# Transformer block with two attentions: cross-attention maxima moved into the FF banks at the end of the step before

## The edit

For steps 3 to 7 (`early2`), the cross maxima are written into the two banks of the first FF product in place of `ps_f2`. Units 0 to 3 of eight are issued at the end of the step before, between its last FF products, together with the second tile of the self scores; 4 to 7 come at T = 1, 2 and 3. `output` comes behind unit 5, at T = 2. The projections of q and k move to T = 4, 5, 6, 8 and g = 3. The transposed row of the maxima moves from T = 7 to T = 4, the load of the Exp table stands before the last FF copy, and the four groups of `unread` products are gone from these steps. In every step, `ff1` of tile 2 is issued before the second repeat of the reciprocals and not behind the first output projection. At FF tiles 5 and 6 one maximum unit goes between a tile's first and second product.

```diff
+        EARLY2, EARLY2_REST, EARLY2_BANKS = 4, {1: (4,), 2: (5,), 3: (6, 7)}, (0, 0, 1, 0, 1, 0, 1, 0)
+        QK_SELF_EARLY, QK_CROSS_EARLY = {4: 0, 5: 1, 6: 2, 8: 3}, {3: 4}
+        def early2(i):
+            return 2 < i < B
         def max2_at(i):
-            return MAX2_AT_1 if i == 1 else MAX2_AT
+            return EARLY2_REST if early2(i) else MAX2_AT_1 if i == 1 else MAX2_AT
+        def mt2_at(i):
+            return 4 if early2(i) else MT2_AT
+        def row2_at(i):
+            return 5 if early2(i) else MT2_AT
+        def values_at(i):
+            return (4, 5, 7, 9) if early2(i) else (3, 5, 7, 9)
+        def max2_banks(i, u):
+            return [ps_ff1[EARLY2_BANKS[u]]] * 2 if early2(i) else ps_f2
         def ctx_at(i):
-            return 1 if i > 2 else 3
+            return 4 if early2(i) else 1 if i > 2 else 3
...
# GpSimd, step
                     rstd(2, i - 2)
+                    after_norm(2, i - 2)
                     add_bias(0, i)
...
# ScalarE, step, FF tile m
+                    if m == NM - 1 and early2(i + 1):
+                        load_table(ACT.Exp, exp_table, i + 1)
...
# TensorE, maxima2
                 if u == 0:
-                    if e < B - 1:
+                    if early:
+                        pe.wait_ge(ffp_done.sem, ffp_done.at(e - 2, NM - 1))
+                    elif e < B - 1:
...
+                if early and u == 1:
+                    pe.wait_ge(max2_red.sem, max2_red.at(e, 1))
+                if early and u == 2:
+                    pe.wait_ge(ffp_done.sem, ffp_done.at(e - 2))
-                if u >= 2 and e < B - 1:
+                if u >= 2 + early and e < B - 1:
                     pe.wait_ge(max2_red.sem, max2_red.at(e, u - 1))
...
# TensorE, attention
-                        if T in FILL_MAX2 and FFN in before_of(i) and SELF in on:
+                        if T in FILL_MAX2 and FFN in before_of(i) and SELF in on and not early2(i):
                             unread(FILL_MAX2[T], take_pv(0, 0, i, on, bank_of))
                         for u in max2_at(i).get(T, ()):
-                            maxima2(u, i - 1, on, ps_f2)
+                            maxima2(u, i - 1, on, max2_banks(i, u))
...
# TensorE, step
                 def tile(m):
                     if FFN in on:
                         ff1(m, i - 2, bank_of)
+                    if early2(i + 1) and m == NM - 1:
+                        maxima2(0, i, on, max2_banks(i + 1, 0))
                     if FFN in on and m > 1:
                         ff2(m - 2, i - 2, on)
...
                 pairs_maxima("v")
+                if FFN in on:
+                    ff1(2, i - 2, bank_of)
                 if CROSS in on:
                     spread_rec(1, i - 1, take(tab, ("rb", 1), i))
                 if SELF in on:
                     out_proj(0, i, take(tab, ("oproj", 0), i))
-                if i == B - 1:
+                if FFN in on:
                     ff2(0, i - 2, on)
-                else:
-                    tile(2)
...
                 for m in range(5, NM):
+                    if m in (5, 6) and QKV in on:
+                        first, second = MAX_AT[m]
+                        ff1(m, i - 2, bank_of)
+                        maxima1(first, i + 1, take(tab, ("max", first), i))
+                        ff2(m - 2, i - 2, on)
+                        maxima1(second, i + 1, take(tab, ("max", second), i))
+                        continue
...
+                if early2(i + 1):
+                    following = ring(streams_of(i + 1), on)
+                    maxima2(1, i, on, max2_banks(i + 1, 1))
+                    scores1(0, i + 1, take(tab, ("st", 0), i))
+                    ff2(NM - 2, i - 2, on)
+                    maxima2(2, i, on, max2_banks(i + 1, 2))
+                    scores1(1, i + 1, take(following, ("st", 1), i + 1))
+                    maxima2(3, i, on, max2_banks(i + 1, 3))
+                    ff2(NM - 1, i - 2, on)
+                    return
                 if FFN in on:
                     ff2(NM - 2, i - 2, on)
                 if QKV in on:
                     if FFN in on:
                         pe.wait_ge(ffp_done.sem, ffp_done.at(i - 2, NM - 1))
                         unread(FILL_MAX, ps_ff1[(NM - 2) % 2])
                     scores1(0, i + 1, take(tab, ("st", 0), i))
                 if FFN in on:
                     if QKV in on:
                         unread(FILL_FF, ps_ff1[(NM - 2) % 2])
                     ff2(NM - 1, i - 2, on)
...
# VectorE, attention
                         for u in max2_at(i).get(T, ()):
-                            reduce2(u, i - 1, ps_f2)
+                            reduce2(u, i - 1, max2_banks(i, u))
+                    if early2(i) and T == 2:
+                        output(i - 3)
...
# VectorE, step
-                if FFN in on:
+                if early2(i + 1):
+                    for u in range(1, EARLY2):
+                        reduce2(u, i, max2_banks(i + 1, u))
+                if FFN in on and not early2(i + 1):
                     output(i - 2)
```

More of the change, by code:

```diff
@@ L239, in xattn_block, with qk_at @@
         TAIL_REC, TAIL_PROJ = 4, 6
-        def qk_at(on):
+        def qk_at(on, i):
+            if early2(i):
+                return QK_SELF_EARLY, QK_CROSS_EARLY
             return (QK_SELF, QK_CROSS) if CROSS in on else (QK_FIRST, {})
@@ L911, in exps @@
                 for T in range(NT):
-                    if T == MT2_AT and CROSS in on:
+                    if T == row2_at(i) and CROSS in on:
                         max_row(1, i - 1, ps_f2[1])
@@ L1019, in step @@
                 if QKV in on:
-                    load_table(ACT.Exp, exp_table, i + 1)
+                    if not early2(i + 1):
+                        load_table(ACT.Exp, exp_table, i + 1)
                     exps1(0, i + 1, tab["st", 0][0])
@@ L1167, in qk @@
                 if m == 0:
-                    if CROSS in on:
+                    if CROSS in on and not early2(e - 1):
                         pe.wait_ge(max2_red.sem, max2_red.at(e - 2))
@@ L1225, in maxima2 @@
                 (T0, nt), h = MAX2_PAIRS[u // 2], u % 2
+                early = early2(e + 1)
                 if u == 0:
-                    if e < B - 1:
+                    if early:
+                        pe.wait_ge(ffp_done.sem, ffp_done.at(e - 2, NM - 1))
+                    elif e < B - 1:
                         pe.wait_ge(out_ready.sem, out_ready.at(e - 2))
@@ L1284, in take_pv @@
                 pe.wait_ge(ffp_done.sem, ffp_done.at(i - 3))
+                if early2(i):
+                    pe.wait_ge(max2_red.sem, max2_red.at(i - 1))
                 if QKV in on:
@@ L1420, in attention @@
                 for T in range(NT):
-                    if SELF in on and T:
+                    if SELF in on and T > early2(i):
                         scores1(T, i, take(tab, ("st", T), i))
                     if CROSS in on:
-                        if T in FILL_MAX2 and FFN in before_of(i) and SELF in on:
+                        if T in FILL_MAX2 and FFN in before_of(i) and SELF in on and not early2(i):
                             unread(FILL_MAX2[T], take_pv(0, 0, i, on, bank_of))
                         for u in max2_at(i).get(T, ()):
-                            maxima2(u, i - 1, on, ps_f2)
+                            maxima2(u, i - 1, on, max2_banks(i, u))
                     if i == 0 and T == 2:
                         bias_w1_columns()
-                    if T == MT2_AT and CROSS in on:
+                    if early2(i) and T == 4 and QKV in on:
+                        qk(0, i + 1, on)
+                    if T == mt2_at(i) and CROSS in on:
+                        pe.wait_ge(out_ready.sem, out_ready.at(i - 3))
                         max_turn(1, i - 1, ps_f2[1])
-                    if T in qk_at(on)[0] and QKV in on:
-                        qk(qk_at(on)[0][T], i + 1, on)
+                    if T in qk_at(on, i)[0] and QKV in on and not (early2(i) and T == 4):
+                        qk(qk_at(on, i)[0][T], i + 1, on)
                     if SELF in on and T == ctx_at(i):
                         ctx_turn(i, take_pv(0, 1, i, on, bank_of))
-                    if SELF in on and T % 2 and T > 1:
-                        values1(T // 2 - 1, i, take_pv(0, T // 2 - 1, i, on, bank_of))
+                    if SELF in on and T in values_at(i):
+                        g = values_at(i).index(T)
+                        values1(g, i, take_pv(0, g, i, on, bank_of))
                 if SELF in on and CROSS not in on:
@@ L1445, in attention @@
                         values1(NG - 1, i, take_pv(0, NG - 1, i, on, bank_of))
-                    if g in qk_at(on)[1] and QKV in on:
-                        qk(qk_at(on)[1][g], i + 1, on)
+                    if g in qk_at(on, i)[1] and QKV in on:
+                        qk(qk_at(on, i)[1][g], i + 1, on)
                     if g == TR3_AT and FFN in on and SELF in on:
@@ L1613, in step @@
```

(21 more changed lines are left out.)

## The program it belongs to

```python
h1 = _ln(x, n1_g, n1_b)
x = _attn(h1, h1, q1, k1, v1, o1_w, o1_b, heads) + x
h2 = _ln(x, n2_g, n2_b)
x = _attn(h2, context, q2, k2, v2, o2_w, o2_b, heads) + x
h3 = _ln(x, n3_g, n3_b)
proj = h3 @ ff_w1 + ff_b1
a, g = jnp.split(proj, 2, axis=-1)
ff = a * jax.nn.gelu(g, approximate=False) @ ff_w2 + ff_b2
return ff + x
```

## Baseline

| | |
|---|---|
| Time before, median of 3 runs | 673.29 us (673.24 to 674.04) |
| The profiled execution's own time | 673.37 us |
| Its span, slowest core | 671.8 us (cores: 666.1 to 671.8) |
| TensorE products busy | 592.6 us, 88% |
| VectorE busy | 450.8 us, 67% |
| ScalarE busy | 315.8 us, 47% |
| GpSimd busy | 182.9 us, 27% |
| Mean granted TensorE clock, dies 0 and 1 | 0.943, 0.940 |

### Its profile

The page is one execution under the profiler, slowest core; times in us unless marked ns, Lnnn a source line. Parts: engine busy times, 40 slices in busy tenths (PEclk is TensorE's granted clock), DMA queues, the critical chain, the costliest instruction groups (busy, mean ns, idle before and its releaser), DMA issues.

```text
span 671.8 us, 17478 instructions; the slowest of 8 cores (666.1 to 671.8 us)
## 1 busy us (share of the span) xinstructions
PE 592.6 (88%) x5964; PEld 419.3 (62%) x5964; DVE 450.8 (67%) x969; ACT 315.8 (47%) x473; POOL 182.9 (27%) x188
## 2 busy tenths in 40 slices
PE   4857975695789999999999999999999998999997
PEld 4623533353446776677657775677567846886886
DVE  3898868468777775778577757776777666644421
ACT  0236545454465237633663356434752385346332
POOL 5054046004421313141223113222313131323332
PEclk9957877596889999999999999999999999999999
DMA  8950030133104111411123111301041102011000
GB/s 239 334 179 6 33 82 21 35 76 84 49 9 110 31 30 47 97 43 31 47 68 72 32 45 28 94 21 38 21 111 30 36 22 61 1 33 46 1 20 21
DMA packets 36901, 40.02 MB, mean 60 GB/s; under 512 B 10584, under 2 KB 31616, under 8 KB 36432
## 3 DMA queue, kind: packets, MB, share of 16 engines
q1 hardware_dynamic: 34800, 29.73, 16.7%
q10 hardware_dynamic: 2016, 9.18, 4.3%
HBM read 16.50 MB, written 2.62 MB: 28 GB/s over the span
## 4 chain that ended last, share of the span: by engine, by line
PE 64%; DVE 19%; issue 9%; ACT 4%; DMA 2%; DVEq 1%; POOL 1%; SPq 0%; ACTq 0%; POOLq 0%
PE ps L1152 35%; PE ps L1408 9%; PE ps L1299 5%; DVE m_q L2038 5%; PE ps L1311 3%; PE ps L1145 3%; PE ps L1217 2%; PE ps L1260 2%; ACT probs L870 2%; PE ps L1271 2%; DMA probs<-in_v 2%; DVE o_c L2070 1%; DVE m_q L2047 1%; DVE xhat L1951 1%; PE ps L1241 1%
## 5 line engine op out<-in xcount | busy, mean ns | idle before, releaser
L1152 PE MATMUL ps<-ah,w 128*128 128x256 f16 x960 | 153.2, 273 | 1.4 <-DVE ah L1963 0.7
L624 POOL TENSOR_TENSOR ff_l<-ff_g,ff_h 128x256 fp32r<-128x256 f32 x80 | 58.7, 734 | 245.6 <-ACT ff_h L906 245.4
L1152 PEld LDWEIGHTS ps<-ah,w 128*128 128x128 f16 x960 | 93.8, 98 | 21.8 <-issue 9.8
L870 ACT ACTIVATE probs<-ps,sc 128x1024 f32<-128x1024 f32 x80 | 85.7, 1110 | 42.8 <-PE ps L1260 42.6
L2038 DVE TENSOR_REDUCE m_q<-ps 128x4 f32<-128x1024 f32 x80 | 95.5, 1217 | 12.7 <-PE ps L1217 11.7
L1152 PE MATMUL ps<-al,w 128*128 128x256 f16 x320 | 87.2, 272 | 0.0
L906 ACT ACTIVATE ff_h<-ff_g 128x256 fp32r<-128x256 f32 x80 | 33.3, 416 | 99.1 <-DVE ff_g L2089 99.1
L896 ACT ACTIVATE ff_g<-ps,cvec,sc 128x256 f32<-128x256 f32 x80 | 45.0, 563 | 73.2 <-PE ps L1152 70.1
L2089 DVE SCALAR_TENSOR_TENSOR ff_g<-ps,cvec,ff_g 128x256 f32<-128x256 f32 x80 | 38.5, 481 | 59.1 <-ACT ff_g L896 56.4
L1408 PE MATMUL ps<-w_h,ff_h 128*128 128x320 f32 x160 | 55.4, 346 | 1.6 <-POOL ff_l L624 1.5
L879 ACT ACTIVATE probs<-ps,sc 77x1024 f32<-77x1024 f32 x40 | 44.1, 1110 | 18.3 <-PE ps L1271 18.1
(11 more groups left out here) (198 smaller groups left out, 1235.0 us busy)
## 6 DMA issues: line engine op xcount, KB each, us to landing
w<-in_w ACTq DMA_DIRECT2D x3, 1152.0 KB, 20.6
o_c<-o_raw SPq DMA_DIRECT2D x16, 192.0 KB, 3.6
x_in<-in_x SPq DMA_DIRECT2D x8, 320.0 KB, 3.1
xb<-in_x SPq DMA_DIRECT2D x8, 320.0 KB, 2.9
out<-late SPq DMA_DIRECT2D x8, 320.0 KB, 2.2
q<-qk_h SPq DMA_DIRECT2D x16, 128.0 KB, 2.6
k<-qk_h SPq DMA_DIRECT2D x16, 128.0 KB, 2.1
o_c<-o_raw SPq DMA_DIRECT2D x16, 128.0 KB, 3.6
```

The costliest lines, as they stand in the source:

```text
L624: nc.gpsimd.tensor_tensor(ff_l[:, m % 2], ff_g[:, m % 2], ff_h[:, m % 2].bitcast(f32), ALU.subtract).then_inc(ffl_done.sem, 1)
L870: nc.scalar.activation(probs[:, T % NP, :], flat[s][:, :], ACT.Exp, scale=sc[:, E1:E1 + 1]).then_inc(exp_done[0].sem, 1)
L1152: last = mm(dst, lhs, rhs, start=(n == 0), stop=(n == len(pairs) - 1))
```

## On the chip

The edit hardly moved the run time (+0.46%).

The changed kernel takes 677.44 us (median of 7 runs, 676.27 to 679.15) and the kernel before, run beside it, 674.04 us (672.80 to 675.67). The ratio is 1.0046, 95% interval 1.0031 to 1.0061: slower, by about 3.1 us. The forecast was 664.5 us, with a range of 658.5 to 670.5.

The account below looks back on a forecast made before the run. The prediction took TensorE, nearly full from step 2 on, to bound the kernel where the change acts. From 673.3 us it took 10.8 for unread products and 3 for waits, gave back 5: 664.5 us, range 658.5 to 670.5.

Parts of the forecast that it names:

- What is taken off: the unread products, 10.8 us: Four groups of four unread products per step, five steps, each holding TensorE's queue about 0.54 us: 10.8 us saved.
- Waits taken away, 3 us: Third FF tile moved ahead covers value-copy waits, split tiles most waits for maxima: of 5.3 us, 3 counted as saved.
- What is given back, 1 us a step: Attention gaps before tile 4, cross scores short of filler, table load delaying the last FF product: 1 us a step, 5 us.
- half a us of waiting for exponentials before tile 4: In the attention, TensorE has less to do before tile 4 and waits about half a us for exponentials.
- run short of filler: Cross scores, 1.11 us of ScalarE each, can lack filler since two of three cross-stage projections moved ahead.
- the table load: Standing before the last FF copy, it delays the last FF product; counted within the 1 us a step.
- The other side, the clock, at 684 us: Gaps at tile 4 put about 4 us of work per step at half clock, costing 20 us; chance of slower 0.08.

## Afterwards

### Why the prediction was wrong

**The main cause.** The change is slower by 3.1 us because its two reorderings in the FF phase (the third FF tile ahead of the second repeat of the reciprocals, and a maximum between the two products of FF tiles 5 and 6) cost more than its early cross maxima gain. With both reorderings put back and the maxima left early, the kernel took 670.63 us, 0.9959 of before. The changed kernel stands at 1.0046; the difference, 0.0087 of 673 us, is 5.9 us. The rest of the change, the early maxima with all that moves with them, is worth 2.8 us. With only the third FF tile put back the ratio was 1.0005, with only the interleaved maxima put back 1.0009. In steps 3 to 6, where the clock is full in all these traces, the reorderings cost 4.8 us (284.53 against 279.76) and the rest of the change gains 3.6 (279.76 against 283.36 before).

**What is taken off: the unread products, 10.8 us. This step failed, and it was the largest term.** The prediction took the spacing of 0.54 us between the start of a group of unread products and the start behind it, times 20 groups, and called it issue time on a full engine. It said itself that they covered a wait, and counted them all the same. TensorE was indeed never idle there, but the products stood in that wait. With nothing but the unread products taken out of the kernel before, the first and the second FF product of the last tile stayed 4.91 us apart (4.92 with them), and 0.92 us of waiting for GpSimd's low part showed up in their place. The other two groups stand in the attention: from the start of that second product to the next kv projection it was 23.08 and 23.09 us without them and 23.07 with them in step 3, and 23.16 and 23.17 against 23.39 in step 4, on cores whose clock stayed up. The term is 0 to 0.2 us a step, not 2.2. A row of busy time cannot tell such a product from a needed one; what the next needed instruction depends on can.

**Waits taken away, 3 us. This failed too: other waits, longer in sum, came in their place.** The third FF tile ahead of the second repeat took away 2.6 us of waiting for the value copy in four steps and brought 5.3 us of waiting for the attention output's low part. The repeat starts a chain (VectorE 0.95 us, ScalarE 0.84, GpSimd 1.17 and 0.67) that ends at the second output projection. In step 5 it began 1.0 us later, and FF tile 2, which had stood inside the chain's time, now stood ahead of it: the chain took 5.60 us, with work for 4.26 us, where the kernel before had work for 5.86. The stretch from the kv projection to that output projection grew from 15.89 to 16.64 us; with the tile put back alone it was 15.89. The prediction looked at the wait that the tile would cover, and not at what the delayed repeat starts nor at what the tile had covered. The interleaved maxima took away 2.7 us of waiting for reductions in the same four steps and brought 3.7 us of waiting for the low part of q2, since a maximum, which writes the PSUM slot that the low part is made from, moved ahead of the FF product that had covered that wait. Most of the cost is that of tile 5: with the third FF tile put back, four steps took 281.80 us with tiles 5 and 6 both split, 280.10 with tile 6 alone, and 279.76 with neither. The interleaving costs most in step 6, 1.5 us, where there was no wait for a maximum to save.

**What is given back, 1 us a step.** Partly right. The attention still shortened, by 1.3 to 1.6 us in steps 3 to 6. Forecast was half a us of waiting for exponentials before tile 4; those waits fell instead, from 2.1 to 0.3 us in four steps, and 2.5 us of waiting for the cross maxima's reductions came in. The cross scores did run short of filler: 2.0 us in four steps ahead of the transposes, for an exponential of the cross scores. The end of a step grew: from the first to the second FF product of the last tile it is 4.92 us before and 5.52 or 5.53 after in steps 3 and 4 (5.21 and 5.59 in step 5), as four maxima and a score tile are more work than the wait had room for. How much of that is due to the table load was not tried.

**The other side, the clock, at 684 us.** The mechanism was named rightly, its place and its price wrongly. In steps 3 to 6 of the changed kernel the clock stays at 1.00: maxima, scores and projections stand where the unread products stood. It falls in step 7, on 7 of 8 cores, where no projection is left to put between the tiles. With eight unread products put back there alone, the clock stayed up on all cores, the stretch from the last FF product to the kv projection shrank from 20.99 to 20.03 us on the slowest core, and the kernel took 675.63 us, ratio 1.0029; its interval, 1.0018 to 1.0041, still overlaps that of the changed kernel, 1.0031 to 1.0061. What the products are for was seen without them in the kernel before: 678.52 us, ratio 1.0079, with the clock at 0.66 and 0.50 in two stretches of 4 us in step 4 on the slowest core and a group of `values` products at 1.94 us for 1.07. There a fall of the clock lengthened the stretch to the kv projection by 1.1 to 2.5 us, not by 4. This bears on the rule of the Trainium skill, "TensorE: Matmul & The Clock Gate", section "Part 1: The HAM clock gate": "the default state is throttled, and activity releases the throttle". By that rule the unread products hold the clock by their activity, and the traces agree: in steps 3 to 6 of the kernel before the clock was 1.00 on all eight cores with them, and without them it fell in one to three of these steps on every core. It is not certain from step to step: with the same gaps in step 3 the slowest core kept 1.00.

**The sum.** Predicted: -10.8 and +5 for the early maxima with the unread products gone, -3 for the reorderings. Shown: the early part as a whole -2.8 us, the two reorderings +5.9 us, in which the clock of step 7 shares: it fell on 7 cores of the changed kernel, on 5 with both reorderings put back, on 8 with the tile put back and on 2 with the maxima put back. What that fall adds to the sum in each kernel is not settled to better than the 1.1 us between the changed kernel and the one with unread products in step 7.

### What to carry to other kernels

Before a product that nobody reads is counted as time to be won, look at what the next needed instruction waits for: in the kernel before, removing 80 of them won at most 0.2 us a step and lost 5.2 us in all by the clock. They are free only where they stand in a wait: in step 7 of the changed kernel eight of them, with the wait put in front of them, cost 0.55 us of the 1.5 that the full clock gave back. Before work is moved into a wait, follow what the instruction it is put ahead of starts on the other engines, and ask what the work covered where it stood: a repeat delayed by 1.0 us, with the FF tile gone from behind it, left TensorE waiting 1.3 us for an output projection at the end of the chain. And when a change bundles one idea with two reorderings, time them apart: one part won 2.8 us and the others lost 5.9.

### What the runs showed of the hardware

- Short gaps, each under 1 us (0.92, 0.59 and 0.68 us within about 5 us), were followed by a granted clock of 0.66 and 0.50 in the next two 4 us stretches, without any long pause of TensorE; on other cores and in other steps the same gaps were not.
- Two groups of four products in step 7, about 0.5 us each, kept the clock at 1.00 on all eight cores, where it had fallen on seven.
- At the half clock sixteen `values` products took 1.94 us, at the full clock 1.07 us; on the slowest core the stretch around them grew by 1.1 to 2.5 us.
